# Mean term of the first norm added to y ahead of rstd, block sums by one instruction, a fourth accumulator for y

## What was changed

Block sums: the separate transpose of `sums` is gone; the reduction reads its input transposed itself (`apply_transpose`). The row sums are taken out of the folded result by a product with a mask of each partition's own block and one reduction, in place of four copies. The mean term is added to y straight out of the accumulator (`centre`: y - mean * c) before rstd is there, and `normalised` then does centred * rstd + w; only the last graph, which is projected in two halves, keeps the old order (`shift_last`, `normalised_half`). The fourth graph's projection of each batch but the last accumulates in the bank of `p_stat`, where it had shared a bank with the first one's. The places of the statistics, of the beta product and its additions, of two aggregations in the first batch and of the residual products change as well. Semaphore declarations and buffer names are left out of the diff.

```diff
         rq = sb("rq", [P, RS, COLS])
         sums = sb("sums", [P, 2, COLS])
-        blocks = sb("blocks", [P, 2, COLS])
         block_sums = sb("block_sums", [P, 2, GB * BLOCKS])
         row_sums = sb("row_sums", [P, 2, GB])
+        own_sums = sb("own_sums", [P, 2 * GB, BLOCKS])
         fold = sb("fold", [P, P])
-        shift_y = sb("shift_y", [P, DI])
+        own_block = sb("own_block", [P, BLOCKS])
+        centred = sb("centred", [P, 2, DI])
         ys = sb("ys", [P, 2, DI])
         yh = sb("yh", [P, 2, DI], F32R)
         yl = sb("yl", [P, 2, DI], F32R)
...
         halves = [slice(i * HALF, (i + 1) * HALF) for i in range(2)]
         gt_halves = prep4[:, :HALF], stat4[:, :HALF]
         p_fold = p_prep[:, :2 * GB * BLOCKS]
-        fold4 = p_fold.rearrange("p (i g q) -> p i g q", i=2, g=GB)
+        fold3 = p_fold.rearrange("p (i q) -> p i q", q=BLOCKS)
         sum1, sumsq1 = (row_sums[:, i] for i in range(2))
         deg, degs, be, dsafe, drec, above = (small[:, i] for i in range(6))
...
                         cols = slice(half * DI // 2, (half + 1) * DI // 2)
                         found.append(Piece(GB * b + g + half, g, cols, True, p_at[half], agg_acc))
                 else:
-                    found.append(Piece(GB * b + g, g, slice(0, DI), False, p_main[(HT + g) % MAIN], p_agg))
+                    y_acc = p_main[(HT + g) % MAIN] if g < MAIN else p_stat
+                    found.append(Piece(GB * b + g, g, slice(0, DI), False, y_acc, p_agg))
             return found
         def batches(body):
...
                 if b > 1:
                     pe.wait_ge(var1_steps, VAR1_STEPS * (b - 1))
+                    pe.wait_ge(centred_ready, GB * (b - 1))
                 for half, ready in enumerate((beht_first_ready, beht_last_ready)):
                     pe.wait_ge(ready, b + 1)
                     for i in range(HALF):
...
                 if ht >= MAIN:
                     pe.wait_ge(r_ready, HT * b + ht - MAIN + 1)
-                elif b > 0:
-                    pe.wait_ge(ys_ready, GB * (b - 1) + ht + 2)
+                elif b > 0 and ht < MAIN - 1:
+                    pe.wait_ge(centred_ready, GB * (b - 1) + ht + 2)
                 if b == 0 and ht % W1_TILES == 0:
                     pe.wait_ge(w1l_ready[ht // W1_TILES], 1)
                 for dt in range(DT):
...
             def weight_beta():
-                pe.wait_ge(var1_steps, BLOCKS)
+                pe.wait_ge(var1_steps, 1)
                 pe.wait_ge(sum_high_ready, 2)
                 pe.matmul(p_prep[:], ones_r[:], sum_high[1], start=True, stop=False)
                 pe.wait_ge(sum_low_ready, 2)
...
                 if i == 0 and ht == (3 if first else 1) and not last_batch:
                     transpose_operator(b + 1)
-                if (i, ht) == (1, 6 if first else 1 if last_batch else 0):
+                if (i, ht) == (1, 6 if first else 2):
                     statistics(b, last_batch)
                 if (i, ht) == (2, 1) and first:
                     column_sums()
+                if (i, ht) == (2, 5) and first:
                     weight_beta()
-                if (i, ht) == (2, 4 if last_batch else 2) and not first:
+                if (i, ht) == ((3, 2) if first else (2, 4 if last_batch else 3)):
                     aggregate_y(b, of_batch[0])
-                if (i, ht) == (3, 5) and first:
+                if (i, ht) == (3, 6) and first:
                     aggregate_y(b, of_batch[1])
                 if i == GB and ht == 2:
...
                     pe.wait_ge(r_ready, HT * b + HT + i - MAIN + 1)
                 elif not last_batch:
-                    pe.wait_ge(ys_ready, GB * b + i - MAIN + 1)
+                    pe.wait_ge(gt_ready, 2 * b + 4)
                 acc = piece.y_acc[:, piece.cols]
                 rows = slice(piece.g * P, (piece.g + 1) * P)
                 for ht in range(HT):
...
                     project(b, i, piece, first, last_batch)
                     if not last_batch:
                         aggregate_x(b + 1, i)
-                    if i == 2:
-                        aggregate_y(b, of_batch[0 if first else 1])
+                    if i == 2 and not first:
+                        aggregate_y(b, of_batch[1])
                     if i == 3 and not last_batch:
                         aggregate_y(b, of_batch[2])
                 if last_batch:
...
                 dve.wait_ge(fold_steps, 1)
                 for q in range(1, BLOCKS):
                     dve.tensor_copy(fold[:, q * BLOCK:(q + 1) * BLOCK], fold[:, :BLOCK]).then_inc(fold_steps, 1)
-            def transpose_sums(b, i):
+                dve.tensor_reduce(own_block[:], ident[:].rearrange("p (q i) -> p q i", i=BLOCK), AX.X, ALU.add)\
+                   .then_inc(own_block_ready, 1)
+            def sum_blocks(b, i):
                 dve.wait_ge((sum_steps, sumsq_steps)[i], SUM_STEPS * (b + 1))
-                dve.transpose(blocks[:, i], sums[:, i]).then_inc(blocks_ready[i], 1)
-            def sum_blocks(b, i):
-                dve.wait_ge(blocks_ready[i], b + 1)
-                dve.tensor_reduce(block_sums[:, i], blocks[:, i].rearrange("p (c j) -> p c j", j=BLOCK), AX.X, ALU.add)\
-                   .then_inc(block_sums_ready, 1)
+                dve.tensor_reduce(block_sums[:, i], sums[:, i].rearrange("p (c j) -> p c j", j=BLOCK), AX.X, ALU.add,
+                                  apply_transpose=True).then_inc(block_sums_ready, 1)
             def first_norm(b):
                 n = VAR1_STEPS * b
                 dve.wait_ge(stats_done, b + 1)
-                for q in range(BLOCKS):
-                    rows = slice(q * BLOCK, (q + 1) * BLOCK)
-                    dve.tensor_copy(row_sums[rows], fold4[rows, :, :, q]).then_inc(var1_steps, 1)
-                n += BLOCKS
+                if b == 0:
+                    dve.wait_ge(own_block_ready, 1)
+                dve.tensor_tensor(own_sums[:], fold3, own_block[:].unsqueeze(1).to_broadcast([P, 2 * GB, BLOCKS]),
+                                  ALU.mult).then_inc(var1_steps, 1)
+                dve.wait_ge(var1_steps, n + 1)
+                dve.tensor_reduce(row_sums[:].rearrange("p i g -> p (i g)"), own_sums[:], AX.X, ALU.add)\
+                   .then_inc(var1_steps, 1)
+                n += 2
                 dve.wait_ge(var1_steps, n)
                 dve.tensor_scalar(negmean1, sum1, -1.0 / DH, None, ALU.mult).then_inc(var1_steps, 1)
                 dve.wait_ge(var1_steps, n + 1)
...
                 dve.wait_ge(var1_steps, n + 3)
                 dve.scalar_tensor_tensor(var1, var1, EPS, msq1, ALU.add, ALU.subtract).then_inc(var1_steps, 1)
-            def shift(b, g):
-                if g == 0:
-                    dve.wait_ge(shift1_ready, b + 1)
-                if GB * b + g > 0:
-                    dve.wait_ge(ys_ready, GB * b + g)
-                dve.scalar_tensor_tensor(shift_y[:], cbb[:], shift1[:, g:g + 1], wbb[:], ALU.mult, ALU.add)\
-                   .then_inc(shift_ready, 1)
+            def centre(b, piece):
+                if b == 0 and piece.g == 0:
+                    dve.wait_ge(cbb_ready, 1)
+                if piece.g == 0:
+                    dve.wait_ge(var1_steps, VAR1_STEPS * (b + 1))
+                if piece.n > 1:
+                    dve.wait_ge(ys_ready, piece.n - 1)
+                dve.wait_ge(y_done, piece.n + 1)
+                dve.scalar_tensor_tensor(centred[:, piece.n % 2, piece.cols], cbb[:, piece.cols],
+                                         negmean1[:, piece.g:piece.g + 1], piece.y_acc[:, piece.cols],
+                                         ALU.mult, ALU.add).then_inc(centred_ready, 1)
             def normalised(b, piece):
-                dve.wait_ge(shift_ready, GB * b + piece.g + 1)
+                if b == 0 and piece.g == 0:
+                    dve.wait_ge(wbb_ready, 1)
+                if piece.g == 0:
+                    dve.wait_ge(rstd1_ready, b + 1)
+                dve.wait_ge(centred_ready, piece.n + 1)
+                dve.scalar_tensor_tensor(ys[:, piece.n % 2, piece.cols], centred[:, piece.n % 2, piece.cols],
+                                         rstd1[:, piece.g:piece.g + 1], wbb[:, piece.cols],
+                                         ALU.mult, ALU.add).then_inc(ys_ready, 1)
+            def shift_last():
+                g = GB - 1
+                dve.tensor_tensor(shift1[:, g:], negmean1[:, g:], rstd1[:, g:], ALU.mult).then_inc(shift_steps, 1)
+                dve.wait_ge(shift_steps, 1)
+                dve.wait_ge(ys_ready, GB * NB - 2)
+                dve.scalar_tensor_tensor(centred[:, 1], cbb[:], shift1[:, g:], wbb[:], ALU.mult, ALU.add)\
+                   .then_inc(shift_steps, 1)
+            def normalised_half(piece):
+                dve.wait_ge(shift_steps, 2)
                 dve.wait_ge(y_done, piece.n + 1)
                 dve.scalar_tensor_tensor(ys[:, piece.n % 2, piece.cols], piece.y_acc[:, piece.cols],
```

(61 more changed lines are left out.)

## The program it belongs to

```python
def hypergraph_conv(x, adj, W, b):
    H = (adj != 0).astype(x.dtype)
    w = adj.reshape(N, -1)[:, :C]                 # first row of adj
    xw = jnp.einsum('ncd,hd->nch', x, W)
    Dn = 1 / (H @ w);  Be = 1 / H.sum(axis=1)      # 0 where not positive
    m = Be[:, :, None] * jnp.einsum('nce,nch->neh', H, xw)
    return Dn[:, :, None] * jnp.einsum('nce,neh->nch', H, m) + b   # G xw + b

h = relu(hypergraph_conv(x, adj, W1, b1))          # 512 -> 1024
h = (h - mean(h)) * rsqrt(var(h) + 1e-5) * gamma + beta
y = hypergraph_conv(h, adj, W2, b2)                # 1024 -> 512
out = layernorm(x + y + x)                         # no scale, no bias
```

## Baseline

| what | value |
|---|---|
| time before, median of 3 runs | 246.41 us (245.22 to 246.85) |
| profiled execution, its own time | 244.84 us |
| its span, slowest core (core 7) | 243.3 us; all cores 241.3 to 243.3 us |
| busy PE / PEld / DVE / ACT / POOL | 92% / 76% / 77% / 45% / 15% of the span |
| mean granted clock of core 7 | 0.977 of full speed; other cores 0.982 to 0.991 |
| chain that ended last | PE 55%, DVE 20%, issue 12%, SPq 4%, DMA 4%, ACT 3% |
| DMA | 14.15 MB, 58 GB/s over the span |

### One profiled run, no edit

One profiled execution on the slowest core, in us unless ns is written; L12 is line 12 of the kernel. 1 busy time (PEld: TensorE's weight loads), 2 busy tenths in 40 slices (PEclk: granted clock), 3 DMA queues, 4 the chain that ended last, 5 costly groups with the idle time before them and its releaser, 6 DMA issues.

```text
span 243.3 us, 3865 instructions; the slowest of 8 cores (241.3 to 243.3 us)
## 1 busy us (share of the span) xinstructions
PE 224.5 (92%) x1065; PEld 184.4 (76%) x1065; DVE 187.9 (77%) x401; ACT 109.3 (45%) x180; POOL 37.4 (15%) x52
## 2 busy tenths in 40 slices
PE   7679999789599999998999999998999999999981
PEld 7478888568388888886888888886888888878880
DVE  3518999999898769996775679995965478886982
ACT  2167869701332678740222578630213678601221
POOL 1035040000202304000101312002010331002123
PEclk9979999999889999999999999999999999999996
DMA  3995601410000001836000004000000004000022
GB/s 79 318 282 143 175 1 43 118 59 0 0 3 0 0 1 41 205 146 167 7 3 0 0 3 156 19 1 0 3 0 0 3 1 172 0 0 3 0 85 89
DMA packets 10212, 14.15 MB, mean 58 GB/s; under 512 B 848, under 2 KB 4944, under 8 KB 10192
## 3 DMA queue, kind: packets, MB, share of 16 engines
q1 hardware_dynamic: 10192, 13.91, 19.3%
HBM read 9.71 MB, written 4.19 MB: 57 GB/s over the span
## 4 chain that ended last, share of the span: by engine, by line
PE 55%; DVE 20%; issue 12%; SPq 4%; DMA 4%; ACT 3%; DVEq 1%; POOLq 0%; POOL 0%; ACTq 0%
PE p_main L441 7%; PE p_main L320 7%; PE p_main L442 7%; PE p_main L316 7%; PE p_main L315 7%; PE p_main L443 7%; DMA x_sb<-w2t 4%; DVE sums L700 3%; PE p_at L307 3%; DVE rl L819 3%; SPq L240 2%; DVE blocks L723 2%; SPq L242 1%; PE p_agg L399 1%; DVE shift_y L666 1%
## 5 line engine op out<-in xcount | busy, mean ns | idle before, releaser
L315 PE MATMUL p_main<-ath,w1h 128*128 128x512 f32 x128 | 51.0, 399 | 0.0
L316 PE MATMUL p_main<-ath,w1l 128*128 128x512 f32 x128 | 50.5, 395 | 0.0
L441 PE MATMUL p_main<-w2h,rh 128*128 128x512 f32 x120 | 49.3, 410 | 0.9 <-DVE w2l L656 0.5
L320 PE MATMUL p_main<-atl,w1h 128*128 128x512 f32 x128 | 49.9, 395 | 0.1
L442 PE MATMUL p_main<-w2l,rh 128*128 128x512 f32 x120 | 48.0, 400 | 0.0
L443 PE MATMUL p_main<-w2h,rl 128*128 128x512 f32 x120 | 47.8, 399 | 0.0
L819 DVE TENSOR_TENSOR rl<-rr,rh 128x512 fp32r<-128x512 f32 x32 | 22.2, 695 | 11.4 <-ACT rr L528 11.4
L320 PEld LDWEIGHTS p_main<-atl,w1h 128*128 128x128 f32 x128 | 24.0, 188 | 6.1 <-issue 0.5
L316 PEld LDWEIGHTS p_main<-ath,w1l 128*128 128x128 f32 x128 | 24.1, 188 | 5.4
L315 PEld LDWEIGHTS p_main<-ath,w1h 128*128 128x128 f32 x128 | 24.1, 188 | 5.4
L441 PEld LDWEIGHTS p_main<-w2h,rh 128*128 128x128 f32 x120 | 22.9, 191 | 6.6 <-issue 1.7
(11 more groups left out here) (115 smaller groups left out, 315.8 us busy)
## 6 DMA issues: line engine op xcount, KB each, us to landing
x_sb<-x SPq DMA_DIRECT2D x4, 1024.0 KB, 7.7
out<-t_sb SPq DMA_DIRECT2D x3, 1024.0 KB, 4.8
adjt_sb<-adjt SPq DMA_DIRECT2D x8, 128.0 KB, 3.7
t_sb<-w1t SPq DMA_DIRECT2D x2, 512.0 KB, 9.9
resid<-w1t SPq DMA_DIRECT2D x2, 512.0 KB, 11.1
x_sb<-w2t SPq DMA_DIRECT2D x1, 1024.0 KB, 9.4
t_sb<-w2t SPq DMA_DIRECT2D x1, 1024.0 KB, 8.4
out<-t_sb SPq DMA_DIRECT2D x4, 256.0 KB, 2.0
```

What stands on the lines that cost most here:

```text
L315: pe.matmul(p_main[ht % MAIN][:], w1h[:, dt, cols], ath[:, dt], start=dt == 0, stop=False)
L316: pe.matmul(p_main[ht % MAIN][:], w1l[:, dt, cols], ath[:, dt], start=False, stop=False)
L320: last = pe.matmul(p_main[ht % MAIN][:], w1h[:, dt, cols], atl[:, dt], start=False, stop=dt == DT - 1)
L441: pe.matmul(acc, rh[:, ht, rows], w2h[:, ht, piece.cols], start=ht == 0, stop=False)
```

## Forecast, written ahead of the run

TensorE was taken to bound the kernel. Waits of 4.3 us (first batch) and 2.3 us (others) go, about 6.6 us, less 1 us and 0.5 us: net 5 us, 241.4 us, 8 times in 10 between 239.6 and 243.9.

## Measured

Run time went down by 1.6%.

The changed kernel takes 242.12 us (median of 4 runs, 241.84 to 242.34) against 246.63 us of the kernel before (4 runs, 245.22 to 247.84). The ratio is 0.9843 with a 95% interval of 0.981 to 0.9875, that is 3.1 to 4.7 us. The time lies inside the range that was forecast, 0.7 us above the forecast of 241.4 us.

A forecast was written before the change was run, and what follows sets the result against it.

The forecast's parts named there:

- the wait for the block sums: Batches after the first: TensorE's 2.3 us wait goes, as sums come about 1.8 us sooner and their matmul sits later.
- The first batch: First batch, around the column sums: nearly all of 4.3 us goes, against some 1 us for a new wait.
- the wait ahead of the second column-sum matmul: First batch: TensorE loses 2.73 us while VectorE adds beta products, copies rows and splits the sum; nearly all goes.
- a new wait: First batch: TensorE, now further ahead of VectorE, waits for the third piece's split before its aggregation, some 1 us.
- The clock: First batch, after the column-sum wait: the clock falls, eight steps take 3.40 us instead of 1.84, another 1.56 us lost.
- The last batch: Last batch's tail: each piece's mean term waits for y, costing about 0.5 us, VectorE having no spare step.
- rstd sooner buys nothing: Path to y: rstd starting sooner gains nothing, since TensorE shows no wait for it.
- The rival that the transposing reduction costs several times a plain one: VectorE's block sums: a dearer transposing reduction would make the kernel slower; slower by over 1% from any cause: 0.04.
- The other rival: Every batch's aggregation: mean additions hold up VectorE, 4 batches of 2 us, 249 us; slower by over 1%, any cause: 0.04.

## Review

### Why the prediction came close, and which step missed

The forecast was 241.4 us; the kernel took 242.12 us against 246.63 us. The main cause is shown by runs: with the block sums by one instruction as the only change, the kernel took 241.78 us against 245.65 us (ratio 0.9831), as much as the whole change (ratio 0.9843). The second sufficient cause for the two middle batches is the later place of the statistics matmul: moved alone, with the first G y one tile later, it gave 242.9 us against 245.65 us (ratio 0.9878). Either one ends TensorE's wait there, about 1.2 us a batch, so neither is needed beside the other: the changed kernel with the block sums back in two steps kept its middle batches and took 242.57 us against 245.81 us (ratio 0.9867). Added up from the first projection to TensorE's end, on a core with a steady clock, the block sums alone are even 0.8 us better than the whole change (190.42 against 191.19 us; 193.87 us before).

**Middle batches: right.** The prediction put the wait for the block sums at 2.3 us in total over the last three batches and let it go. It went in all three. From the first projection to the next batch's first hidden matmul the two middle batches took 29.89 us each and now 28.65 and 28.62 us, 2.5 us together.

**The first batch: this step failed.** The prediction took 2.73 us for the wait ahead of the second column-sum matmul and 1.56 us for the clock that falls after it, less 1 us for a new wait: 3.3 us net. The first wait did go, from a step of 2.95 us to 0.23 us. But on a core with a steady clock the stretch from the first projection to the next batch's first hidden matmul shrank only from 35.95 to 35.23 us, and on the slowest core of before, whose clock fell, from 37.48 to 35.26 us, 2.2 us in place of 3.3 us. The deduction was mis-sized: in place of 1 us, about 2 us of new waits appeared (a step of 1.44 us ahead of G x, where 0.23 us is the rule, and 1.74 us ahead of the third G y, where 0.8 us is). It also named the wrong instruction: TensorE waits for the split of G x and for the second piece's residual addition, which VectorE runs right behind the third piece's split that was named. VectorE hardly pauses there (three times 0.23 us in 22 us), so a wait that is shortened by a new order comes back later in the batch. With the old order of the beta work put back, the column sums waited 1.5 us again and the stretch was only 0.3 us longer. With the two-step block sums put back instead, it was 0.8 us longer, 36.06 us, no better than before; with the one-step sums as the only change it was 35.12 us. What shortens the first batch is less work on VectorE.

**The clock: right only for some cores.** The prediction read the fall from the slowest core and booked its 1.56 us in full. In the profiled execution of before the mean granted clock between 62 and 70 us was 0.79 on cores 4, 6 and 7, behind the wait for the column sums; matmuls of 512 columns then followed each other after 0.43 us where 0.23 us is the rule elsewhere. These are the lower and the higher of the two levels, 1.2 and 2.4 GHz. The other five cores show a granted clock of 1.00 there, behind a step of 2.60 us on one and of 2.93 to 2.96 us on four. The Trainium skill, "TensorE: Matmul & The Clock Gate", section "Part 1: The HAM clock gate", states these two levels and that an engine left idle drops to the lower one. At the lower level the trace's 0.43 us agrees with the page's 426.7 ns for 512 columns; at the higher one the page has 215.7 ns and the trace 0.23 us, and the trace's figure is the one used here. The slowest core of before was one with the fall: from its first projection on it stood 4.2 us above a core after the change, a steady core of before 2.7 us. That the forecast came near is in part luck, as it took a fall that three of eight cores showed for certain. For the other executions only the span and the mean clock of each core are recorded, not the clock of this stage, so the share of the fall in the measured 3.1 to 4.7 us stays open.

**The last batch: the size was near, the reason partly.** The prediction deducted 0.5 us because the mean term now waits for y on a VectorE with no spare step. The last stretch, from the first projection to TensorE's end, grew from 27.30 to 27.74 us although its own wait for the block sums went; against the kernel with the places alone (27.04 us) that is 0.7 us lost. About 0.5 us of it lies ahead of the second G y: VectorE builds the last graph's shift ahead of a residual addition that this G y waits for. With the mean term back in its old form but the early shift kept, TensorE still waited 0.7 us there and the stretch stayed at 27.68 us; so the early shift is enough for this part, without a mean term that waits for y. With the mean term kept and the shift moved behind that addition, the wait went and another of 0.27 us came ahead of the third G y, 27.56 us. The remaining 0.2 us are a pause of VectorE ahead of the last ys in which it waits for nothing that the profile shows; what it is stays open. No run of the changed kernel takes out both the early shift and the mean term, so how much the mean term costs by itself is not shown, and the reason that was given holds at most in part.

**"rstd sooner buys nothing": right.** With the old norm put back the middle stretches stayed at 28.63 us and the kernel took 242.85 us against 245.65 us (ratio 0.9884). Its interval (0.9844 to 0.9923) overlaps that of the whole change. The one stretch that grew is the first batch's, which waits longer for the split of G x (a step of 2.23 to 2.25 us in place of 1.44 us) and lost clock behind it on four of eight cores.

**The rival that the transposing reduction costs several times a plain one** did not come about: 709 ns against 679 ns. The Trainium skill, "Vector Engine (DVE) Microarchitecture Reference", section "3.8 The reshape front-end and per-opcode configuration", says that the 32 x 32 transpose ahead of the lanes keeps up one element a cycle per lane; these rows agree, as the transpose adds 30 ns. The other rival, that mean additions waiting for y make TensorE wait at every batch's aggregation, did not come about either: in the middle batches of the changed kernel no such wait shows, and they take 28.65 and 28.62 us.

### What to carry to other kernels

Before a wait of the busiest engine is booked as a gain, look at the engine it waited for through to the end of the stage: if that one hardly pauses, a new order only moves the wait, and taking work off it is what counts. Where a wait ends because a result arrives late, try the cheap cure first, a later place for the instruction that needs it: here two lines of order gave 2.3 of the 2.5 us in the middle batches. And compare stretches of the bounding engine core by core. Outside the batch in which the clock fell on some cores they agreed within 0.15 us, where single runs of one kernel spread over 2 us.

### What the runs showed of the hardware

A reduction that transposes 32 x 32 blocks on the way took 709 ns for 128 x 512 fp32 values, a plain one 679 ns and a transpose alone 700 ns.

TensorE's clock fell or not from core to core behind waits of the same length. Behind the wait for the column sums, a step of 2.95 us from the matmul ahead of it, it fell on three of eight cores of the kernel before and on one of eight when only the places in TensorE's order were moved (a first batch of 37.09 us against 35.95 us). Behind a step of 2.15 us there it fell on one of eight when only the block sums were made one instruction (36.74 us against 35.12 us). With the old norm on the changed kernel it fell on four of eight, behind a step of 2.23 to 2.25 us ahead of G x. On the changed kernel with the old order of the beta work, and with the block sums back in two steps, no core showed a long first batch. Each of these falls cost 1.1 to 1.6 us.

In the changed kernel core 1 has a first batch of 35.60 us where the others have 35.23 to 35.27 us; its granted clock was 0.90 between 50 and 62 us, ahead of the column sums. With the last graph's shift moved later core 1 shows the same, 35.70 us and 0.89.
